# A segment-sum kernel: index tables spread over the first ticks, chunk places computed in partitions, and TensorE products that nobody reads

### Which function is being tuned?

```python
h = relu(layernorm(x))                                  # x: (12500, 128)
agg0 = segment_sum(edge_attr_64 @ W_edge.T, dst)        # 200000 edges -> 12500 nodes
deg  = clip(segment_sum(ones, dst), 1.0)
x = x + concat([h @ W_self.T, (agg0 / deg) @ W_neigh.T]) @ W_final.T + b_final
h = relu(layernorm(x))
agg1 = segment_sum(edge_attr_128, dst)
x = x + relu(concat([h, agg1]) @ W1 + b1) @ W2 + b2
```

### What was edited?

Four parts. (1) `relative`, `table` and `copy_table` of the three later zones move from ticks 0-2, 0-2 and 1-3 to ticks (0, 3, 5), (2, 5, 7) and (3, 6, 8). (2) The places of the chunks among the sums are computed by VectorE with chunks in partitions (128 x 4), ahead of their transposition by TensorE, instead of on one partition (1 x 512) behind it; `one_hots(1)` moves ahead of them. (3) TensorE gets products whose results nobody reads: 18 instead of 5 of them at the start, begun after VectorE's own fill of `ones_f`, 5 behind the first table, 4 in each of ticks 0 to 4, and 3 in each of the four ticks after the last group's `neigh`. (4) The normalization's shift `-mean * rstd` of a group is made in one VectorE operation per tile, with per-partition scalars, instead of one per group.

```diff
-    WARM_UP = 5
-    N_CONST = 10
-    COPIED_AT = (1, 2, 3)
+    WARM_UP = 18
+    N_CONST = 9
+
+    RELATIVE_AT, TABLE_AT, COPIED_AT = (0, 3, 5), (2, 5, 7), (3, 6, 8)
...
-        wrapped = sb("wrapped", [1, CH, 4], I16)
+        wrapped = sb("wrapped", [P, 4], I32)
+        placed = sb("placed", [P, 4])
+        is_upper = sb("is_upper", [P, 1])
+        put_at = sb("put_at", [P, 1])
...
-            const(nc.gpsimd.memset(ones_f[:], 1.0))
...
-                    nc.tensor.matmul(ps[:, 2, 0:P], ones_f[:], ident[:], start=True, stop=True)
+                    nc.tensor.matmul(ps[:, 2, 0:P], ones_f[:], ones_f[:], start=True, stop=True)
+
+            def keep_busy(bank, n):
+
+                for i in range(n):
+                    nc.tensor.matmul(ps[:, bank, 0:P], ones_f[:], ident[:], start=True, stop=True)
...
-                    last = nc.tensor.matmul(ps_base[:, b * CH:(b + 1) * CH], firsts[:, b:b + 1], ident[:], start=True, stop=True)
+                    last = nc.tensor.matmul(ps_base[:, b * CH:(b + 1) * CH], placed[:, b:b + 1], ident[:], start=True, stop=True)
...
+            pe.wait_ge(s_ones, 1)
+            warm_up()
             pe.wait_ge(s_const, N_CONST)
-            warm_up()
             table(0)
+            keep_busy(2, 5)
             for t in range(TICKS):
                 if t < CH:
                     sums(t)
+                if t < 5:
+                    keep_busy(BANK_TP, 4)
+                if NEIGH[-1] < t < NEIGH[-1] + 5:
+                    keep_busy(0, 3)
                 if t == 0:
                     bases()
-                if t < 3:
-                    table(ZONES[t + 1])
+                if t in TABLE_AT:
+                    table(ZONES[TABLE_AT.index(t) + 1])
...
-                nc.vector.scalar_tensor_tensor(nmr1[:, u, 0:nt], mv1[:, u, 0:nt, 0], -1.0, rstd1[:, u, 0:nt], ALU.mult,
-                                               ALU.mult).then_inc(s_nmr1, 1)
+                for j in range(nt):
+                    last = nc.vector.tensor_scalar(nmr1[:, u, j:j + 1], mv1[:, u, j, 0:1], rstd1[:, u, j:j + 1], -1.0, ALU.mult, ALU.mult)
+                last.then_inc(s_nmr1, 1)
...
             nc.vector.memset(dst_i[96:128, LAST_E:12 * P], 0).then_inc(s_dst_clear, 1)
+            nc.vector.memset(ones_f[:], 1.0).then_inc(s_ones, 1)
             nc.vector.memset(agg[:, :, 0:START_CLEAR], 0.0).then_inc(s_zero, 1)
+
+            dve.wait_ge(s_const, N_CONST)
+            link(nc.vector.tensor_scalar(is_upper[:], chunk_no[:], float(SPLIT), None, ALU.is_ge))
+            nc.vector.tensor_scalar(put_at[:], is_upper[:], float(UPPER_AT - FIRST_W), float(FIRST_W), ALU.mult, ALU.add)
+            link(nc.vector.tensor_scalar(is_upper[:], is_upper[:], 16384.0, None, ALU.mult))
             dve.wait_ge(s_dst0, 16)
...
             one_hots(0)
+            one_hots(1)
             dve.wait_ge(s_dst, 80)
...
-            nc.vector.memset(nviol[:], 0.0).then_inc(s_firsts, 1)
-            for t in range(1, AHEAD):
+
+            link(nc.vector.tensor_scalar(placed[:], firsts[:], 0.0, 16383.0, ALU.max, ALU.min))
+            link(nc.vector.tensor_scalar(wrapped[:], placed[:], float(FIRST_W), float(FIRST_W), ALU.max, ALU.subtract))
+            nc.vector.tensor_scalar(placed[:], placed[:], is_upper[:, 0:1], None, ALU.add)
+            link(nc.vector.tensor_scalar(wrapped[:], wrapped[:], 4 * GW - 1, None, ALU.bitwise_and))
+            nc.vector.scalar_tensor_tensor(placed[:], wrapped[:], put_at[:, 0:1], placed[:], ALU.add, ALU.min).then_inc(s_firsts, 1)
+            for t in range(2, AHEAD):
                 one_hots(t)
-
             dve.wait_ge(s_psbase, 1)
-            nc.vector.tensor_scalar(base[0:1, :, :], ps_base.rearrange("p (b c) -> p c b", b=4), 0.0, 16383.0, ALU.max,
-                                    ALU.min).then_inc(s_base, 1)
+            nc.vector.tensor_copy(base[0:1, :, :], ps_base.rearrange("p (b c) -> p c b", b=4)).then_inc(s_base, 1)
             dve.wait_ge(s_base, 1)
-            nc.vector.tensor_scalar(wrapped[0:1, :, :], base[0:1, :, :], float(FIRST_W), float(FIRST_W), ALU.max, ALU.subtract).then_inc(s_base, 1)
...
-            dve.wait_ge(s_base, 5)
             places = {0: load_bases(ORDER[0])}
...
-                    if t < 3:
-                        relative(ZONES[t + 1])
+                    if t in RELATIVE_AT:
+                        relative(ZONES[RELATIVE_AT.index(t) + 1])
```

More of the change, by code:

```diff
@@ L341, in build_gnn @@
         s_const, s_dve, s_passed = sem("s_const"), sem("s_dve"), sem("s_passed")
-        s_dst_clear, s_dst0, s_dst, s_firsts, s_rel, s_tab, s_untab, s_base = (
-            sem(n) for n in ("s_dst_clear", "s_dst0", "s_dst", "s_firsts", "s_rel", "s_tab", "s_untab", "s_base"))
+        s_dst_clear, s_ones, s_dst0, s_dst, s_firsts, s_rel, s_tab, s_untab, s_base = (
+            sem(n) for n in ("s_dst_clear", "s_ones", "s_dst0", "s_dst", "s_firsts", "s_rel", "s_tab", "s_untab", "s_base"))
         s_psbase, s_w, s_wps, s_wsb = (sem(n) for n in ("s_psbase", "s_w", "s_wps", "s_wsb"))
@@ L1177, in scale_2 @@
                 dve.wait_ge(s_rstd2, q + 1)
-                nc.vector.scalar_tensor_tensor(nmr2[:, u, 0:nt], mv2[:, u, 0:nt, 0], -1.0, rstd2[:, u, 0:nt], ALU.mult,
-                                               ALU.mult).then_inc(s_nmr2, 1)
+                for j in range(nt):
+                    last = nc.vector.tensor_scalar(nmr2[:, u, j:j + 1], mv2[:, u, j, 0:1], rstd2[:, u, j:j + 1], -1.0, ALU.mult, ALU.mult)
+                last.then_inc(s_nmr2, 1)
             def result(q):
@@ L1199, in _ @@
             nc.vector.tensor_copy(firsts[64:96, 3:4], dst_i[64:96, 0:1])
+            nc.vector.memset(nviol[:], 0.0)
             link(nc.vector.tensor_copy(firsts[96:128, 0:4], dst_i[96:128, 0:12 * P:3 * P]))
-            nc.vector.memset(nviol[:], 0.0).then_inc(s_firsts, 1)
-            for t in range(1, AHEAD):
+            link(nc.vector.tensor_scalar(placed[:], firsts[:], 0.0, 16383.0, ALU.max, ALU.min))
[4 more added lines that the diff above has]
+            for t in range(2, AHEAD):
                 one_hots(t)
             dve.wait_ge(s_psbase, 1)
-            nc.vector.tensor_scalar(base[0:1, :, :], ps_base.rearrange("p (b c) -> p c b", b=4), 0.0, 16383.0, ALU.max,
-                                    ALU.min).then_inc(s_base, 1)
+            nc.vector.tensor_copy(base[0:1, :, :], ps_base.rearrange("p (b c) -> p c b", b=4)).then_inc(s_base, 1)
             dve.wait_ge(s_base, 1)
-            nc.vector.tensor_scalar(wrapped[0:1, :, :], base[0:1, :, :], float(FIRST_W), float(FIRST_W), ALU.max, ALU.subtract).then_inc(s_base, 1)
[L1210 to L1215, removed]
-            dve.wait_ge(s_base, 5)
             places = {0: load_bases(ORDER[0])}
```

### Where does the old version spend its time?

How to read it: one execution, slowest core, us unless ns; L and a number is a source line. 1 busy time by engine, 2 the same in 40 slices (tenths; PEclk the granted TensorE clock), 3 DMA queues, 4 the chain that set the end, 5 groups by cost and what they waited for, 6 DMA issues and landing times.

```text
span 550.2 us, 25690 instructions
## 1 busy us (share of the span) xinstructions
PE 486.7 (88%) x10813; PEld 432.4 (79%) x10813; DVE 413.1 (75%) x1252; ACT 178.7 (32%) x397; POOL 380.1 (69%) x524
## 2 busy tenths in 40 slices
PE   5468868979999989989999998989899999899993
PEld 4457767878798878978788887978689878888782
DVE  5433786867898779988899798889877989856522
ACT  0001102424262433524333442352433454222201
POOL 2736746586869867798777987787776686873820
PEclk9667898999999999999999999999999999999996
DMA  8924999999999999999999999999999999987801
GB/s 289 388 58 147 381 370 348 339 367 322 345 322 303 344 324 365 328 321 320 362 358 310 364 343 333 341 315 305 364 314 339 371 320 327 351 279 258 336 23 32
DMA packets 113228, 169.52 MB, mean 308 GB/s; under 512 B 5486, under 2 KB 84310, under 8 KB 113111
## 3 DMA queue, kind: packets, MB, share of 16 engines
q1 hardware_dynamic: 85843, 154.42, 80.6%
q10 hardware_dynamic: 27268, 13.43, 8.5%
HBM read 161.43 MB, written 6.40 MB: 305 GB/s over the span
## 4 chain that ended last, share of the span: by engine, by line
PE 74%; issue 9%; DVE 5%; POOL 3%; DVEq 1%; ACT 0%; ACTq 0%; POOLq 0%
PE ps L636 27%; PE ps L654 15%; PE ps L638 5%; PE ps L723 5%; PE ps L702 5%; PE ps L714 4%; PE ps L674 4%; PE ps L683 4%; PE ps L716 3%; POOL hot_sum L527 1%; POOL hot_part L527 1%; PE ps L663 1%; DVE agg L1066 1%; DVE onehot L1036 1%; POOL x L499 1%
## 5 line engine op out<-in xcount | busy, mean ns | idle before, releaser
L636 PEld LDWEIGHTS ps<-onehot,ring 128*64 128x64 f32 x3126 | 199.5, 141 | 29.5 <-issue 23.2
L636 PE MATMUL ps<-onehot,ring 128*64 128x64 f32 x3126 | 218.1, 228 | 4.7 <-issue 2.7
L638 PE MATMUL ps<-onehot,ring 128*64 128x64 f32 x3126 | 218.4, 228 | 3.2 <-issue 3.2
L527 POOL TENSOR_TENSOR hot_part<-onehot 128x384 bf16<-128x384 f32 (+2 forms) x128 | 118.6, 926 | 132.7 <-DVE onehot L1036 130.5
L638 PEld LDWEIGHTS ps<-onehot,ring 128*64 128x64 f32 x3126 | 199.5, 141 | 3.5 <-issue 3.4
L1066 DVE TENSOR_TENSOR agg<-ps,agg 128x128 f32 (+1 forms) x319 | 94.6, 297 | 104.0 <-PE ps L663 81.8
L1036 DVE TENSOR_TENSOR onehot<-iota_win,rel 128x384 f32<-128x384 f32 (+3 forms) x192 | 169.9, 885 | 0.1
L654 PE MATMUL ps<-onehot,ring 128*64 128x64 f32 x3126 | 124.1, 226 | 19.8 <-issue 19.6
L654 PEld LDWEIGHTS ps<-onehot,ring 128*64 128x64 f32 x3126 | 110.7, 141 | 22.3 <-issue 22.2
L527 POOL TENSOR_TENSOR hot_sum<-hot_part 128x128 bf16<-128x128 bf16 x96 | 49.2, 512 | 7.5
L938 ACT ACTIVATE hid<-ps,b_col 128x512 f32<-128x512 f32 (+1 forms) x25 | 17.0, 679 | 94.6 <-PE ps L716 94.6
(11 more groups left out here) (121 smaller groups left out, 620.5 us busy)
## 6 DMA issues: line engine op xcount, KB each, us to landing
ring<-in_edge_attr_dram SPq DMA_DIRECT2D x95, 768.0 KB, 5.4
ring<-in_edge_attr_dram SPq DMA_DIRECT2D x96, 384.0 KB, 7.0
ring<-in_edge_attr_dram SPq DMA_DIRECT2D x32, 832.0 KB, 5.8
ring<-in_edge_attr_dram SPq DMA_DIRECT2D x32, 416.0 KB, 7.9
x<-in_x_dram ACTq DMA_DIRECT2D x23, 256.0 KB, 6.6
out_dram<-x ACTq DMA_DIRECT2D x23, 256.0 KB
x<-in_dst_dram SPq DMA_DIRECT2D x1, 384.0 KB
x<-in_dst_dram SPq DMA_DIRECT2D x1, 208.0 KB, 3.4
```

The costliest lines, as they stand in the source:

```text
L527: nc.gpsimd.tensor_tensor(out, a, b, ALU.add).then_inc(s_hotsum, 1)
L636: nc.tensor.matmul(bank[0:H, o:o + WIN], ring128[0:K, slot, u, 0:H], hots, start=u == 0, stop=r == R - 1, skip_group_check=True)
L638: nc.tensor.matmul(bank[H:P, o:o + WIN], ring128[0:K, slot, u, H:D], hots, start=u == 0, stop=r == R - 1, skip_group_check=True)
```

### How fast was the old version?

| | |
|---|---|
| median of 3 runs | 554.14 us (550.71 to 554.32) |
| the profiled execution's own time | 552.04 us |
| its span | 550.2 us |
| PE busy | 486.7 us (88%), 10813 products |
| DVE busy | 413.1 us (75%) |
| POOL busy | 380.1 us (69%) |
| ACT busy | 178.7 us (32%) |
| DMA | 169.52 MB, mean 308 GB/s |
| chain that ended last | PE 74%; issue 9%; DVE 5%; POOL 3% |

### What was predicted before the run?

TensorE was taken to hold most of the kernel, loads close behind, transfers ending the stretch to 95 us. 554.1 - 18.5 (start) - 1.5 (end) + 1 (shift operations, transfers) = about 535; predicted 534, between 527 and 543.

### What happened to the run time?

Change in run time: -2.8%.

The changed kernel takes 536.53 us (median of 4 runs, 535.61 to 538.03) against 553.07 us before; the ratio is 0.9717, with a 95% interval of 0.9669 to 0.9765. That is 16.5 us less, inside the forecast range of 527 to 543, and short of its 534. Ratios and their intervals are of the fast runs alone (those over 1.5% above the fastest run of the same kernel are left out), medians and ranges are of all runs, so a ratio can differ from the quotient of the two medians beside it.

What follows compares the result with a forecast made beforehand.

Steps and rivals of the forecast that it cites:

- The lead at the fourth add: First ticks: without the serial loop, 3.5 us a tick and a fourth add near 26 us, some 24 us ahead.
- The step: Stretch up to 95 us: transfers end it, so only the queues' unused time, 18.5 us, can be won.
- The clock: First ticks: PE's clock falls to 0.56 in the loop; fillers occupy PE's gaps; no separate size given.
- The end: Last group's products ran at half clock; fillers keep the clock up, taking 1.5 us off.
- The shift operations: Split shift operations on VectorE's spare time: 1 us given back for them and the wait for transfers.
- The rival: Fillers and warm-up delay first chunks, clock drops anyway, added VectorE operations cost time each tick: 560 us; slower 0.03.

### Why was the prediction right in direction and size, and which terms missed?

**The main cause.** The gain comes from taking the tables of the three later zones out of the first three ticks (a tick handles one chunk of edges). There VectorE's differences (1.75 us), TensorE's transposition of them and the chunk's products had run one behind the other, at 10.6 us a tick; TensorE waited 14.7 us for the differences between 20 and 54 us, and with the tables apart not at all. With this part alone the kernel took 534.4 us (528.1 to 539.8) against 553.0; with all the other parts and the tables in their old ticks 554.2 us (548.7 to 555.6). The fourth chunk is added up at 29.2 us in the first of these, at 49.9 in the second, and at 50.7 before.

**The lead at the fourth add.** Forecast: near 26 us, 24 us ahead, at 3.5 us a tick. Measured: 30.65 us, 20.1 ahead, at 3.6 us a tick. So the tick was sized right, and the start was not: an add at 26 us wants the first one near 15.5 us (three ticks of 3.5 us ahead of it), and it came at 19.91, hardly before the old 20.18. Making the chunks' places in partitions did shorten the last step before it, from 3.7 to 1.6 us between the read of the places and the first add. But the first table now started at 8.80 us instead of 7.16, behind the 18 warm-up products, which ran from 1.91 to 8.87 us. In another kernel with the same 18 products they were done 1.3 us sooner, and the first add stood at 18.60 us, as with only 5 of them (18.62); so this part varies from one execution to another.

**What can be kept.** The step said that transfers end the stretch up to 95 us and that 18.5 us, the queues' unused time, is what can be won. The size held: the lead was 16.8 us at the 21st tick and 19.0 at the 27th, in one execution. The reason is shown only in part. The queues did fill, from 0.34 to 0.96 in the stretch from 26 to 54 us, and with some 5.3 MB of loads left out the kernel before took 545.2 us instead of 553.4. But with the same loads left out of both kernels the changed one was 12.8 us ahead (532.5 us), where a lead capped by transfers alone should have grown beyond 16.5. GpSimd was then busy 27.0 of 28 us, and VectorE waited 3.5 us for its zeroing of the sums (7.0 us with the tables apart and all loads). With the zeroing moved ahead in the changed kernel, on the other hand, the time stayed at 536.1 us, with the queues at 0.97 and TensorE busy 26.2 of 28 us. Relieving one of them at a time won nothing beyond the scatter, or little: GpSimd's work, which the slow loop had hidden, the transfers and TensorE fill the same ticks. Which of them ends the stretch stays open, and the closeness of 18.5 us is luck in part.

**The clock.** The prediction named the low clock of 0.56 as part of the slow loop and gave the fillers, the products that nobody reads, a share in ending it. They had none that can be measured in the first ticks. Without any filler, but with the tables apart, the clock from 20 to 54 us was 0.95; with the fillers, but with the tables in the loop, it was 0.67. The clock was low where TensorE waited. The Trainium skill, in TensorE: Matmul & The Clock Gate, under What's actually happening, says that the clock is throttled by default and that activity releases it; the trace agrees, with a clock of 0.67 from 40 to 45 us in the changed kernel right after a stretch with 3.78 us of work in 5, and 1.00 ahead of that. What the low clock itself had cost within the loop was not taken apart.

**The end.** Forecast 1.5 us for fillers that keep the clock up for the last group. From that group's degree to its last addition it was 7.72 us before, 6.58 with the change and 7.89 with the change but no fillers. So the fillers gave 1.3 us, and the end as a whole 1.1, as the split shift takes 0.35 us there instead of 0.17. That term was about right, and it is the one benefit of the fillers that these runs show.

**The term that was mis-sized.** The shift operations, split into one per tile, were put on VectorE's spare, with 1 us for them and the transfers. They cost about 5 us: with the shift in one operation a group again the kernel took 531.3 us instead of 536.5 (ratios to the kernel before 0.9606, 0.9553 to 0.9659, and 0.9717, 0.9669 to 0.9765, measured at different times, each beside the kernel before). The intervals leave 2 to 10 us for it. A split shift is 4 operations in 0.58 us for a group where one took 0.4 to 0.5 in the mean; over the kernel that is 28.4 us of VectorE's time against 22.3. The changed kernel lost 6 us of its lead between ticks 26 and 50, with the shift in one operation 3 us, and with the tables alone nothing. The path from the longer operations to the lost time is not shown: TensorE's wait for a result copied by ScalarE was 5.7 us in those ticks with the split and 2.9 without, but only 2.6 in the kernel without fillers, which has the split and lost 8 us there. Without the split the kernel is 22.1 us faster than before, where the forecast had 20 for the start and the end together; the total of 534 came near because two misses went against each other: by these runs the start gave somewhat more than its 18.5 us, and the split cost more than its 1.

**The other side.** The rival was 560 us, by fillers and warm-up that delay the first chunks, a clock that drops anyway, and VectorE's extra work. Only the last was there in any size, at 5 us instead of more than 20. The first add was not delayed against the kernel before, and the clock from 26 to 54 us rose from 0.70 to 0.88.

### What carries over to other kernels?

Look first for a loop across engines in the trace, one in which each waits for the one ahead of it, and set producer and consumer some ticks apart; a low clock within such a loop may be its result, and a few idle products in each tick (1.16 us in some 10 us) then gave nothing here. When the loop is gone, expect the engines that had worked in its shadow, here GpSimd, the queues and TensorE itself, to take part of the lead: add up their work in the stretch as well as that of the engine that is freed. Do not book small operations on a three-quarters-busy engine as free without a run that leaves them out: here 6 us more of them came with some 5 us more of the kernel's time.

### What was unexpected of the hardware?

One operation on 128x1 elements with two scalars took 207 ns in the mean in VectorE, and four of them 0.58 us; the one operation on 128x4 that they replace took from 0.16 to 1.17 us, 0.4 to 0.5 in the mean. GpSimd's first sum of a chunk, mostly 1.0 us, took 2.57 us in the changed kernel at 21.28 us, while VectorE made its differences, added up a bank and made a one-hot:

```profile
19.80 0.42 POOL L530 TENSOR_TENSOR hot_sum<-hot_sum,hot_part 128x128 bf16<-128x128 bf16 x1
```

```profile
21.28 2.57 POOL L530 TENSOR_TENSOR hot_part<-onehot 128x384 bf16<-128x384 f32 x1 [1.06 <-DVE onehot L1050]
23.93 1.09 POOL L530 TENSOR_TENSOR hot_sum<-hot_part 128x128 bf16<-128x128 bf16 x1
```

The sum on 128x128 behind it took 1.09 us instead of 0.42. The Trainium skill, in GPSIMD Engine Reference, under Specifications, has GpSimd share its SBUF interfaces with VectorE. These rows fit that, and no run here took them apart.
